# LSTM with a mixture-of-experts block on one Trainium2 core: tiles transposed by the DMA as 16-bit pairs, and the routing cut into four chunks

## The chip, the cores and the metric

One Trainium2 chip, one of its NeuronCores. A core has five engines, each with its own instruction stream: TensorE (PE, matrix products into PSUM), VectorE (DVE), ScalarE (ACT), GpSimd (POOL) and SyncE (SP, which here only issues DMAs), and 16 DMA engines that all streams share. Each stream runs in order; the streams meet at semaphores. The metric is the device time in microseconds (us) of one launch; smaller is better.

## The reference

`x` is (32, 128, 128): 32 sequences, 128 time steps, 128 features. An LSTM runs over the 128 steps, then a block with a shared expert and 8 routed experts (the best 2 of 8 for each row) works on all 4096 rows:

```python
def step(carry, xw_t):                      # 128 times, one after the other
    a = xw_t + prev_h @ Wh                  # 32 x 128 times 128 x 512
    ...
    next_c = f * prev_c + i * g
    next_h = o * jnp.tanh(next_c)
...
normed = hidden * rsqrt(mean(hidden**2) + 1e-08) * norm_weight
shared = maximum(normed @ sw1 + sb1, 0) @ sw2 + sb2          # 128 -> 512 -> 128
probs = sigmoid(normed @ router_w.T)                         # 8 experts
scores, idx = top_k(probs, 2);  w = scores / (sum(scores) + 1e-06)
h  = maximum(einsum('td,edh->teh', normed, ew1) + eb1, 0)
eo = einsum('teh,eho->teo', h, ew2) + eb2
x  = x + shared + sum over the two chosen experts of w * eo
```

## The kernel before

All engines walk through one plan of numbered **steps** (class `Plan`, lines 93 to 156). Steps 0 to 127 each hold one LSTM time step; later steps hold only expert work. A step is only an order in each engine's stream, no clock: nothing waits for its number. In every LSTM step PE adds 12 small matmuls to a gate bank (L872), ACT takes the tanh of the gates (L512), DVE forms the cell (L797, L800), ACT takes its tanh (L521), and DVE writes the new state `h_a`, `hs`, `h_b` (L805 to L808), for which the next step's matmuls wait.

Four LSTM steps give a **group**: 128 rows of the hidden state. In a step that divides by four (a row step) PE turns the group's `hs` around into `misc_ps` and adds the router products (`rows`, L886), ACT sums the squares (L518), POOL makes the factor `rms` (L454, L456), and in the step behind it ACT writes the normed rows `x_row` in 32 bits (L530). Its semaphore `misc_read` frees `misc_ps` for PE's next use of it.

The 32 groups are cut into **chunks** (`CHUNKS`, L24: 8, 6, 8, 8 and 2 groups). When a chunk's groups are there, DVE ranks the experts and works out each row's place (`route`, at `PLAN.compare` and `PLAN.count`), POOL scatters each row twice into `x_sorted` in DRAM by indirect DMA (L466, two for each group), so that rows of one expert stand together in tiles of 128, and SP loads the tiles back. A chunk of n groups takes 2n + 7 tiles, since each expert's last tile may be partly empty. `x_sorted` is filled with zeros beforehand (L388, five DMAs issued before the first step).

A tile is a **unit** of expert work, and four make a **quad**. SP loads a routed quad into `x_in` (L409); PE transposes its four tiles into `turn_ps` (`turn`, L921) and reads the expert numbers into a register; ACT and DVE split the result into two 16-bit halves `x_hi` (L501) and `x_lo` (L766). Shared quads are transposed straight from `x_row`. A unit's first layer is 13 matmuls (L949 to L954), ACT's relu is L507, its second layer is 5 (L967, L969, which runs as 8). `PLAN.unit_at` puts one unit into a step. DVE takes a finished quad off PSUM (L774, L777), SP stores it to `eo_sorted` (L398). When a chunk's quads are all stored, POOL gathers two rows for each row of a group (L478, two indirect DMAs, one group in a step, `PLAN.gather`), DVE adds them in (`final`, L786, L788), and SP writes the result (L403). POOL's stream in a step is: `rms` if it is a row step, then a scatter, then a gather.

Of the kernel before, what the change touches and what calls it, by code (L numbers as in the profile page):

```python
# [23 lines left out]
CHUNKS = (8, 6, 8, 8, 2)  # L24
# [20 lines left out]
GIVEN = N + 1 + E  # L45
GATE_ROW = 7
# [15 lines left out]
XR_SLOTS, EO_SLOTS, G_SLOTS, H_SLOTS = 3, 2, 4, 3  # L62
# [22 lines left out]
class Quad:  # L85


    def __init__(self, ready, chunk, first, units):
        self.ready, self.chunk, self.first, self.units = ready, chunk, first, units
        self.shared = chunk is None  # L90


class Plan:


    def __init__(self):
        self.compare, self.count, self.place = {}, {}, {}
        self.scatter = {}
        quads = [Quad(max(GS * QU * (q + 1) + 2, W1_AT + 5), None, QU * q, QU) for q in range(G // QU)]
# [11 lines left out]
        free, last = 0, -2  # L111
        self.unit_at, self.second_at, self.turn_at, self.out_at = {}, {}, {}, {}
        n = 0
        for i, q in enumerate(quads):
            q.i = i
            q.turn = max(q.ready, free - 2, last + 2)
            last = q.turn
            self.turn_at[q.turn] = q
            first = max(q.turn + 2, free)
# [5 lines left out]
            free = first + q.units  # L125
            q.out = free + 1
            self.out_at[q.out] = q
        self.units = n
        self.load = {}
        for i, q in enumerate([q for q in quads if not q.shared]):  # L130
            q.r = i
            q.word = sum(quads_in(c) for c in range(q.chunk)) + q.first // QU
            before = [p for p in quads if not p.shared][i - XR_SLOTS] if i >= XR_SLOTS else None
            at = max(self.scatter[first_group(q.chunk) + CHUNKS[q.chunk] - 1] + 1, before.turn + 1 if before else 0)
            self.load.setdefault(at, []).append(q)
        for i, q in enumerate([q for q in quads if q.shared]):
            q.s = i
        self.routed = [q for q in quads if not q.shared]
# [16 lines left out]
    def loads_before(self, slot, i):  # L155
        return sum(q.r % XR_SLOTS == slot for q in self.routed[:i])
# [14 lines left out]
def turns_x(s):  # L171
    g = s // GS + 2
    return g if s % GS == 2 and g < G else None
# [8 lines left out]
class Uses:  # L182


    def __init__(self):
        self.order = []
        for s in range(PLAN.end):
            if turns_rows(s) is not None:
                self.order.append(("rows", turns_rows(s)))
            if turns_x(s) is not None:  # L190
                self.order.append(("x", turns_x(s)))
            for c in range(NC):
                if PLAN.count[c] == s:
                    self.order.append(("counts", c))

# [16 lines left out]
def adaln_ffn_kernel(nc, x, cond, Wx, Wh, b, nw, rw, sw1, sb1, sw2, sb2, ew1, eb1, ew2, eb2, out):  # L212
    ctx = ExitStack()
    with ctx:  # L214
# [14 lines left out]
        x_row = sb("x_row", [128, G, D])  # L229
# [19 lines left out]
        zeros = sb("zeros", [128, D])  # L249
# [45 lines left out]
        x_in = [sb(f"x_in{i}", [128, QU, D]) for i in range(XR_SLOTS)]  # L295
        x_hi = [sb(f"x_hi{i}", [128, QU * 128], F16) for i in range(2)]
        x_lo = [sb(f"x_lo{i}", [128, QU * 128], F16) for i in range(2)]
# [5 lines left out]
        z_ps = [ps(f"z_ps{i}") for i in range(2)]  # L303
        eo_ps = [ps(f"eo_ps{i}") for i in range(2)]
        turn_ps = ps("turn_ps")
# [3 lines left out]
        x_sorted = [nc.dram_tensor(f"x_sorted{i}", (tiles(i) * 128, D), F32, kind="Internal").ap() for i in range(NC)]  # L309
# [24 lines left out]
        s_x_in = [sem(f"x_in_dma{i}") for i in range(XR_SLOTS)]  # L334
        s_turned, s_hi, s_lo = sem("quad_turned"), sem("x_hi_done"), sem("x_lo_done")
# [20 lines left out]
        def _(sp):  # L356
# [30 lines left out]
            for c in range(NC):  # L387
                sp.dma_start(x_sorted[c].rearrange("(u p) d -> p u d", p=128),  # L388
                             zeros[:, :].unsqueeze(1).broadcast_to([128, tiles(c), D])).then_inc(s_zeroed[c], 16)
# [3 lines left out]
            for s in range(PLAN.end):  # L393
                if s in PLAN.out_at and not PLAN.out_at[s].shared:
# [19 lines left out]
        def _(pool):  # L414
# [14 lines left out]
            nc.gpsimd.memset(eps_rms[:, :], EPS_RMS * D * H_SCALE * H_SCALE)  # L429
# [18 lines left out]
            for s in range(PLAN.end):  # L448
# [8 lines left out]
                for g in range(G):  # L457
                    if PLAN.scatter[g] == s:
# [6 lines left out]
                        for w in range(2):  # L465
                            pool.indirect_dma_start(x_sorted[c][:, :], bass.IndirectOffsetOnAxis(place[c][:, w, j:j + 1], 0),  # L466
                                                    x_row[:, g, :], None).then_inc(s_scatter[c], 16)
# [14 lines left out]
        def _(act):  # L482
# [14 lines left out]
            nc.scalar.copy(x_t[1][:, :], turn_ps[:, 0:128]).then_inc(s_xt01, 1)  # L497

            def quad_hi(q):
                act.wait_ge(s_turned, q.i + 1)  # L500
                nc.scalar.activation(x_hi[q.i % 2][:, 0:q.units * 128], turn_ps[:, 0:q.units * 128], ACT.Copy, scale=X_SCALE).then_inc(s_hi, 1)  # L501
# [525 lines left out]
```

## Time and profile before

| | us |
|---|---|
| median of 3 runs | 492.99 |
| lowest, highest | 492.51, 493.21 |
| the profiled execution | 491.17 |
| its span in the trace | 489.4 |

| engine | busy, share of the span |
|---|---|
| PE matmul | 418.2 us, 85% |
| DVE | 251.5 us, 51% |
| ACT | 222.5 us, 45% |
| POOL | 154.0 us, 31% |

These shares are averages over three stages that have different limits: LSTM steps that hold no unit, LSTM steps that hold one, and the tail with units alone. The limits of each are read from its own rows. The profiled execution is 1.8 us shorter than the median; a sum made from the trace is made against 491.17.

### The profile page before, as it was taken

Reading aid. Unit: us, or ns where it says so; the run is one execution under the profiler, and the core shown is the slowest. Engines: PE = TensorE matmul, PEld = TensorE weight load, DVE = VectorE, ACT = ScalarE, POOL = GpSimd, SP = SyncE. Lnnn points to the kernel's source line nnn. Section 1 sums busy time; section 2 is a strip of 40 time slices with the busy share of each in tenths; the row PEclk is TensorE's granted clock in tenths of the full one; section 3 lists DMA queues with packets and bytes.
Section 4 is the critical chain, followed back from the end, with each engine's and each line's share of the span. In section 5 each row is a group of like instructions: output and inputs, shape, how many; then the busy total and the mean of one; then the engine's idle time right before and its main releaser. Section 6 shows DMA issues by size and latency. Waiting matters only on the chain. (4 is left out here: it accounts for less than half of the span.)

```text
span 489.4 us, 14518 instructions
## 1 busy us (share of the span) xinstructions
PE 418.2 (85%) x5001; PEld 367.2 (75%) x5001; DVE 251.5 (51%) x1138; ACT 222.5 (45%) x616; POOL 154.0 (31%) x246
## 2 busy tenths in 40 slices
PE   4666695695699999999999999999999799999950
PEld 3445594584489889999988999888879678888850
DVE  5676857775346654454786445644845143111331
ACT  2335765453355555555544555555543223333310
POOL 4001001107500064014721767300037772000751
PEclk9999986595579999999999999999999899999985
DMA  5579720001211113102311223220012333221241
GB/s 176 188 208 289 217 68 2 0 2 45 75 46 34 40 62 94 45 24 61 92 52 30 66 84 114 67 68 24 23 40 94 115 100 101 65 60 40 76 118 28
DMA packets 57948, 38.32 MB, mean 78 GB/s; under 512 B 3443, under 2 KB 54423, under 8 KB 57882
## 3 DMA queue, kind: packets, MB, share of 16 engines
q1 hardware_dynamic: 53498, 28.48, 20.0%
q0 software_dynamic: 4096, 8.40, 5.8%
q8 instruction: 46, 0.75, 0.7%
q10 hardware_dynamic: 288, 0.52, 0.3%
q14 instruction: 20, 0.16, 0.1%
HBM read 18.12 MB, written 19.27 MB: 76 GB/s over the span
## 5 line engine op out<-in xcount | busy, mean ns | idle before, releaser
L969 PE MATMUL eo_ps<-w,h 128*128 (+1 forms) x1048 | 149.4, 286 | 0.0
L969 PEld LDWEIGHTS eo_ps<-w,h 128*128 128x128 f32 x1048 | 128.2, 193 | 2.5 <-issue 0.3
L507 ACT ACTIVATE h<-z_ps,z_unit 128x512 f32<-128x512 f32 x131 | 89.5, 683 | 64.4 <-PE z_ps L954 61.3
L954 PE MATMUL z_ps<-x_hi,w 128*128 128x128 f16 x524 | 101.9, 223 | 0.0
L952 PE MATMUL z_ps<-x_hi,w 128*128 128x128 f16 x524 | 101.6, 223 | 0.1
L953 PE MATMUL z_ps<-x_lo,w 128*128 128x128 f16 x524 | 100.6, 221 | 0.0
L512 ACT ACTIVATE gates<-gate_ps,unit 128x128 f32<-128x128 f32 x128 | 47.0, 367 | 86.4 <-PE gate_ps L872 81.3
L478 POOL DMA_INDIRECT got<-eo_sorted,place x64 | 61.1, 955 | 72.9 <-DMA eo_sorted<-eo_sb 51.9
L797 DVE SCALAR_TENSOR_TENSOR uv<-gates 128x64 f32<-128x64 f32 x128 | 28.6, 224 | 100.8 <-ACT gates L512 99.9
L454 POOL TENSOR_TENSOR sum_eps<-sum_sq,eps_rms 128x1 f32<-128x1 f32 x32 | 6.9, 215 | 230.4 <-ACT square L518 230.2
L872 PEld LDWEIGHTS gate_ps<-h_a,wh_parts 128*128 128x128 f16 x1016 | 42.0, 100 | 45.2 <-DVE h_a L805 42.8
L872 PE MATMUL gate_ps<-h_a,wh_parts 128*128 128x32 f16 x1016 | 47.0, 181 | 31.9 <-DVE h_a L805 31.8
L466 POOL DMA_INDIRECT x_sorted<-x_row,place x64 | 62.2, 972 | 18.8 <-issue 18.8
L832 PE MATMUL gate_ps<-x_t,wx 128*128 128x128 f32 x256 | 62.7, 337 | 0.0
L953 PEld LDWEIGHTS z_ps<-x_lo,w 128*128 (+1 forms) x524 | 52.1, 100 | 13.9 <-issue 1.5
L521 ACT ACTIVATE tanh_c<-gates 128x32 f32<-128x32 f32 x128 | 29.3, 229 | 70.5 <-DVE gates L800 69.8
L952 PEld LDWEIGHTS z_ps<-x_hi,w 128*128 (+1 forms) x524 | 51.4, 98 | 3.7 <-issue 0.2
L949 PE MATMUL z_ps<-picks,bias 96*128 96x512 bf16 x131 | 51.0, 389 | 3.3 <-DVE x_lo L766 2.4
L954 PEld LDWEIGHTS z_ps<-x_hi,w 128*128 (+1 forms) x524 | 51.5, 98 | 2.0 <-issue 0.3
L832 PEld LDWEIGHTS gate_ps<-x_t,wx 128*128 128x128 f32 x256 | 51.3, 237 | 1.8
L766 DVE SCALAR_TENSOR_TENSOR x_lo<-turn_ps,x_hi 128x512 f16<-128x512 f32 (+1 forms) x34 | 22.8, 670 | 32.4 <-ACT x_hi L501 32.4
L805 DVE TENSOR_TENSOR h_a<-o_scaled,tanh_c 128x32 f16<-128x32 f32 x128 | 24.6, 192 | 25.9 <-ACT tanh_c L521 25.2
(157 smaller groups left out, 550.1 us busy)
## 6 DMA issues: line engine op xcount, KB each, us to landing
x_in<-x_sorted SPq DMA_DIRECT2D x21, 256.0 KB, 2.9
eo_sorted<-eo_sb SPq DMA_DIRECT2D x21, 256.0 KB
x_sorted<-zeros SPq DMA_DIRECT2D x3, 1472.0 KB, 11.9
x_all<-in_x_dram SPq DMA_DIRECT2D x32, 64.0 KB
w_raw<-in_L_ffn_ew_dram SPq DMA_DIRECT2D x2, 1024.0 KB, 7.8
w<-in_L_ffn_ew_dram SPq DMA_DIRECT2D x4, 512.0 KB, 7.3
out_dram<-x_all SPq DMA_DIRECT2D x32, 64.0 KB
x_sorted<-zeros SPq DMA_DIRECT2D x1, 1216.0 KB, 12.5
```

What stands on the lines that cost most here:

```text
L466: pool.indirect_dma_start(x_sorted[c][:, :], bass.IndirectOffsetOnAxis(place[c][:, w, j:j + 1], 0), x_row[:, g, :], None).then_inc(s_scatt ...
L478: pool.indirect_dma_start(got[g % G_SLOTS][:, w, :], None, eo_sorted[c][:, :], bass.IndirectOffsetOnAxis(place[c][:, w, j:j + 1], 0)).then ...
L507: nc.scalar.activation(h[u % H_SLOTS][:, :], z_ps[u % 2][:, :], ACT.Relu, scale=z_unit[:, 0:1]).then_inc(s_relu, 1)
L512: nc.scalar.activation(gates[s % 2][:, 0:GATES, :], gate_ps[(s // GS) % 2][:, :].rearrange("p (g t n) -> p g t n", g=GATES, n=N)[:, :, s % ...
L521: nc.scalar.activation(tanh_c[:, :], gates[(s + 1) % 2][:, GATES, :], ACT.Tanh, scale=0.5).then_inc(s_tanh_c, 1)
L832: nc.tensor.matmul(gate_ps[g % 2][:, k * 128:(k + 1) * 128], wx[:, k * D:(k + 1) * D], x_t[g % 2][:, :], start=False, stop=False, skip_gro ...
L872: last = nc.tensor.matmul(bank[:, c0:c0 + N], wh_parts[:, w, k * D:(k + 1) * D], state[:, cols], start=False, stop=(s % GS == GS - 1), ski ...
L949: nc.tensor.matmul(z[:, :], bias[:, e, :], picks[:, :, :].rearrange("p k c -> p (k c)"), start=True, stop=False, skip_group_check=True)
L952: nc.tensor.matmul(out_k, w1[:, 0, k, e, :], x_hi[q.i % 2][:, cols], start=False, stop=False, skip_group_check=True)
L953: nc.tensor.matmul(out_k, w1[:, 0, k, e, :], x_lo[q.i % 2][:, cols], start=False, stop=False, skip_group_check=True)
L954: last = nc.tensor.matmul(out_k, w1[:, 1, k, e, :], x_hi[q.i % 2][:, cols], start=False, stop=(k == KT - 1), skip_group_check=True)
L969: last = nc.tensor.matmul(eo, h[u % H_SLOTS][:, k * 128:(k + 1) * 128], w2[:, k, e, :], start=False, stop=(k == KT - 1), skip_group_check= ...
```

## The change

- `CHUNKS` becomes 10, 12, 8 and 2. A chunk's tiles are 2n + 7, so there are 27, 31, 23 and 11, and with the 32 shared ones 124 units where 131 stood.
- `x_row` holds two 16-bit halves. ACT writes the high half at the place of the old write, now ahead of the relu in its step, DVE the low half in the same step, and `misc_read` comes from DVE. The scale 2^9 goes into `rms`, by way of the constants of the squares and the router.
- PE's transposes of quads, `turn_ps`, `x_hi` and `x_lo` are gone. A routed quad comes from `x_sorted`, whose rows are now 256 16-bit numbers (512 bytes as before), by one DMA transpose into `x_parts` (three buffers). A shared quad is first stored from `x_row` to a new DRAM buffer `x_rows`, two steps later brought back by such a DMA transpose, and its first unit comes three steps after that.
- The expert numbers are read into PE's register at the head of a quad's first unit. `z_ps` has three buffers instead of two.
- A group's transpose of `x` for the gates moves from s % 4 == 2 to s % 4 == 3, behind `counts`.
- Scatters skip row steps. The zero fills are written at steps 24, 30, 36 and 42 of SP's stream.

By the plans: before, the steps below 128 without a unit are 0 to 21, 26 to 35 and 40 to 51 (44 of them); now 0 to 22, 27 to 38, 43 to 54, 59 to 63, 99 to 102 and 107 to 114 (64). From step 127 on there are 48 units before and 61 now. Scatters of the second chunk stand at steps 95 to 110 and gathers of the first at 94 to 103; before, the gathers of the first chunk stood at 82 to 88 and scatters at 64 to 69 and 96 to 103.

```diff
-CHUNKS = (8, 6, 8, 8, 2)
+CHUNKS = (10, 12, 8, 2)
+LOAD_STEPS = 3
+ZERO_AT = [24, 30, 36, 42]
...
-            self.count[c] = end + (5 if late else 7)
+            self.count[c] = end + (5 if late else 6)
+            at = self.count[c]
             for i in range(CHUNKS[c]):
-                self.scatter[first_group(c) + i] = self.count[c] + 1 + i
-            ready = self.count[c] + CHUNKS[c] + 3
+                at += 2 if (at + 1) % GS == 0 and at + 1 < T else 1
+                self.scatter[first_group(c) + i] = at
+            ready = at + 2
...
+                if s in PLAN.keep:
+                    q = PLAN.keep[s]
+                    sp.wait_ge(s_misc_read, MISC.of("rows", q.first + q.units - 1) + 1)
+                    sp.dma_start(x_rows[q.first * 128:(q.first + q.units) * 128, :].rearrange("(u p) d -> p u d", p=128),
+                                 x_row[:, q.first:q.first + q.units, :, :].rearrange("p u k d -> p u (k d)")).then_inc(s_saved[q.s], 16)
                 for q in PLAN.load.get(s, []):
-                    sp.wait_ge(s_scatter[q.chunk], 32 * CHUNKS[q.chunk])
-                    if q.r >= XR_SLOTS:
-                        sp.wait_ge(s_turned, PLAN.routed[q.r - XR_SLOTS].i + 1)
+                    if q.shared:
+                        sp.wait_ge(s_saved[q.s], 16)
+                    else:
+                        sp.wait_ge(s_scatter[q.chunk], 32 * CHUNKS[q.chunk])
+                    if q.i >= XT_SLOTS:
+                        p = PLAN.quads[q.i - XT_SLOTS]
+                        sp.wait_ge(s_z, p.unit0 + p.units)
...
-                    sp.dma_start(x_in[q.r % XR_SLOTS][:, 0:q.units, :],
-                                 x_sorted[q.chunk][rows, :].rearrange("(u p) d -> p u d", p=128)).then_inc(s_x_in[q.r % XR_SLOTS], 16)
+                    source = x_rows if q.shared else x_sorted[q.chunk]
+                    sp.dma_start_transpose(x_parts[q.i % XT_SLOTS][:, :, 0:q.units * 128], source[rows, :]).then_inc(s_parts[q.i % XT_SLOTS], 16)
...
-                if s - 1 in PLAN.turn_at:
-                    quad_hi(PLAN.turn_at[s - 1])
+                g = turns_rows(s - 1)
+                if g is not None:
+                    act.wait_ge(s_rms, g + 1)
+                    act.wait_ge(s_raw, g + 1)
+                    nc.scalar.mul(x_row[:, g, 0, :], misc_ps[:, 0:D], rms[:, g:g + 1]).then_inc(s_hi, 1)
...
-                if s - 1 in PLAN.turn_at:
-                    quad_lo(PLAN.turn_at[s - 1])
+                g = turns_rows(s - 1)
+                if g is not None:
+                    dve.wait_ge(s_hi, g + 1)
+                    nc.vector.scalar_tensor_tensor(x_row[:, g, 1, :], misc_ps[:, 0:D], rms[:, g:g + 1], x_row[:, g, 0, :],
+                                                   ALU.mult, ALU.subtract).then_inc(s_misc_read, 1)
```

POOL's stream between two row steps where gathers stand. In the kernel before, these are the gathers of the first chunk (`got` is the buffer gathered into, `eo_sorted0` the chunk's results):

```order
L454 TENSOR_TENSOR sum_eps<-sum_sq,eps_rms 128x1 [waits squares_summed]
L456 TENSOR_TENSOR rms<-sum_eps,minus_half 128x1 [waits eps_added]
L478 DMA got2<-eo_sorted0,place0 128x128 x2
L478 DMA got3<-eo_sorted0,place0 128x128 x2
L478 DMA got0<-eo_sorted0,place0 128x128 [waits final_added]
L478 DMA got0<-eo_sorted0,place0 128x128
L478 DMA got1<-eo_sorted0,place0 128x128 [waits final_added]
L478 DMA got1<-eo_sorted0,place0 128x128
L454 TENSOR_TENSOR sum_eps<-sum_sq,eps_rms 128x1 [waits squares_summed]
```

Four groups are gathered between two factors, 8 indirect DMAs. In the changed kernel, from the factor of row step 96 on (and, from the factor of row step 100 on, once more in the same way):

```order
L469 TENSOR_TENSOR rms<-sum_eps,minus_half 128x1 [waits eps_added]
L491 DMA got2<-eo_sorted0,place0 128x128 x2
L479 DMA x_sorted1<-x_row,place1 3968x256 [waits misc_read]
L479 DMA x_sorted1<-x_row,place1 3968x256
L491 DMA got3<-eo_sorted0,place0 128x128 x2
L479 DMA x_sorted1<-x_row,place1 3968x256 [waits misc_read]
L479 DMA x_sorted1<-x_row,place1 3968x256
L491 DMA got0<-eo_sorted0,place0 128x128 [waits final_added]
L491 DMA got0<-eo_sorted0,place0 128x128
L479 DMA x_sorted1<-x_row,place1 3968x256 [waits misc_read]
L479 DMA x_sorted1<-x_row,place1 3968x256
L491 DMA got1<-eo_sorted0,place0 128x128 [waits final_added]
```

With the last row's partner that is 4 gathers and 3 scatters between two factors, 14 indirect DMAs where 8 stood.

PE's stream where one routed quad ends and the next begins, in the tail. Before:

```order
L969 MATMUL eo_ps<-w,h 128x128
L921 MATMUL turn_ps<-ident,x_in 128x128 [waits x_in_dma1,x_lo_done]
L921 MATMUL turn_ps<-ident,x_in 128x128 x2
L925 TENSOR_LOAD experts [waits experts_done]
L925 ISA x2
L949 REGISTER_ALU [waits relu_done]
```

The changed kernel:

```order
L964 MATMUL eo_ps<-w,h 128x128
L930 TENSOR_LOAD experts [waits experts_done,x_parts_dma0]
L930 ISA x2
L944 REGISTER_ALU [waits relu_done]
L944 ISA
L944 MATMUL z_ps<-picks,bias 128x512
```

The transposes are gone, and the register load stands alone between the quads.

## Rows read from the trace of the kernel before

**Rows 1.** Windows: core, engine busy us (count), granted clock, DMA share, GB/s.

```profile
21.03:37.45 16.42, 11.23 (x123) 8.30 (x122) 12.90 (x59) 6.65 (x26) 1.52 (x4) 1.00 0.80 225
178.04:223.88 45.84, 45.84 (x617) 42.44 (x617) 21.03 (x108) 24.82 (x73) 11.89 (x18) 1.00 0.20 61
404.00:440.00 36.00, 35.96 (x368) 31.67 (x367) 6.99 (x13) 13.28 (x20) 2.37 (x3) 1.00 0.26 76
```

**Rows 2.** Timeline of ACT: start, us, line; gates of steps 4, 12, 66, 82, 127.

```profile
21.03 0.37 ACT L512 ACTIVATE gates<-gate_ps,unit 128x128 f32<-128x128 f32 x1 [0.94 <-PE gate_ps L872]
...
37.45 0.37 ACT L512 ACTIVATE gates<-gate_ps,unit 128x128 f32<-128x128 f32 x1 [0.93 <-PE gate_ps L872]
...
178.04 0.37 ACT L512 ACTIVATE gates<-gate_ps,unit 128x128 f32<-128x128 f32 x1 [0.28 <-PE gate_ps L872]
...
223.88 0.37 ACT L512 ACTIVATE gates<-gate_ps,unit 128x128 f32<-128x128 f32 x1 [0.71 <-PE gate_ps L872]
...
356.26 0.37 ACT L512 ACTIVATE gates<-gate_ps,unit 128x128 f32<-128x128 f32 x1 [0.79 <-PE gate_ps L872]
```

**Rows 3.** Timeline of ACT in the tail: relus around the tail's pause, and the last.

```profile
384.83 0.69 ACT L507 ACTIVATE h<-z_ps,z_unit 128x512 f32<-128x512 f32 x1 [1.21 <-PE z_ps L954]
391.09 0.69 ACT L507 ACTIVATE h<-z_ps,z_unit 128x512 f32<-128x512 f32 x1 [1.20 <-PE z_ps L954]
...
469.75 0.69 ACT L507 ACTIVATE h<-z_ps,z_unit 128x512 f32<-128x512 f32 x1 [1.46 <-PE z_ps L954]
```

**Rows 4.** Timeline of PE: first matmuls of shared units, then of routed units, one turn.

```profile
373.83 0.38 PE L949 MATMUL z_ps<-picks,bias 96*128 96x512 bf16 x1
...
375.73 0.38 PE L949 MATMUL z_ps<-picks,bias 96*128 96x512 bf16 x1
...
405.00 0.38 PE L949 MATMUL z_ps<-picks,bias 96*128 96x512 bf16 x1
...
409.20 0.60 PE L921 MATMUL turn_ps<-ident,x_in 128*128 128x128 f32 x4
409.70 0.39 PE L949 MATMUL z_ps<-picks,bias 96*128 96x512 bf16 x1
...
411.96 0.38 PE L949 MATMUL z_ps<-picks,bias 96*128 96x512 bf16 x1
```

**Rows 5.** Timeline of POOL: the last scatter ahead of step 48's factor, and the factor.

```profile
129.70 0.95 POOL L466 DMA_INDIRECT x_sorted<-x_row,place  x1 [0.30 <-issue]
...
130.96 0.57 POOL L456 TENSOR_TENSOR rms<-sum_eps,minus_half 128x1 f32<-128x1 f32 x1
```

**Rows 6.** Timeline of ACT: the write in step 49; gates of steps 49, 50, 52, 53.

```profile
127.21 0.37 ACT L512 ACTIVATE gates<-gate_ps,unit 128x128 f32<-128x128 f32 x1 [0.94 <-PE gate_ps L872]
...
131.56 0.37 ACT L530 ACTIVATE x_row<-misc_ps,rms 128x128 f32<-128x128 f32 x1 [3.23 <-POOL rms L456]
...
132.01 0.36 ACT L512 ACTIVATE gates<-gate_ps,unit 128x128 f32<-128x128 f32 x1
...
136.21 0.37 ACT L512 ACTIVATE gates<-gate_ps,unit 128x128 f32<-128x128 f32 x1 [0.45 <-PE gate_ps L872]
...
139.63 0.37 ACT L512 ACTIVATE gates<-gate_ps,unit 128x128 f32<-128x128 f32 x1 [0.49 <-PE gate_ps L872]
```

**Rows 7.** Timeline of POOL: pitch of gathers in the LSTM phase.

```profile
236.06 0.94 POOL L478 DMA_INDIRECT got<-eo_sorted,place  x1 [0.30 <-issue]
237.31 1.04 POOL L478 DMA_INDIRECT got<-eo_sorted,place  x1 [0.30 <-issue]
```

**Rows 8.** Windows of 2 us: clock falls and rises around steps 46 and 53.

```profile
112.00:114.00 2.00, 0.95 (x18) 0.72 (x16) 1.31 (x7) 0.75 (x3) 1.39 (x3) 0.60 0.13 45
...
138.00:140.00 2.00, 2.00 (x25) 1.63 (x24) 0.00 (x0) 1.05 (x2) 0.00 (x0) 0.58 0.00 0
```

**Rows 9.** DMA issues: out, in, queue, count, KB each, median us to landing.

```profile
x_in<-x_sorted SPq DMA_DIRECT2D x21, 256.0 KB, 2.9
...
x_sorted<-zeros SPq DMA_DIRECT2D x3, 1472.0 KB, 11.9
```

More of the change, by code:

```diff
@@ L85, with __init__ @@
 class Quad:
-    def __init__(self, ready, chunk, first, units):
-        self.ready, self.chunk, self.first, self.units = ready, chunk, first, units
+    def __init__(self, begin, chunk, first, units):
+        self.begin, self.ready = begin, begin + LOAD_STEPS
+        self.chunk, self.first, self.units = chunk, first, units
         self.shared = chunk is None
@@ L98, in __init__ @@
         self.scatter = {}
-        quads = [Quad(max(GS * QU * (q + 1) + 2, W1_AT + 5), None, QU * q, QU) for q in range(G // QU)]
+        quads = [Quad(max(GS * QU * (q + 1) + 4, W1_AT + 4), None, QU * q, QU) for q in range(G // QU)]
         for c in range(NC):
@@ L110, in __init__ @@
         self.quads = quads
-        free, last = 0, -2
-        self.unit_at, self.second_at, self.turn_at, self.out_at = {}, {}, {}, {}
+        free = 0
+        self.unit_at, self.second_at, self.out_at = {}, {}, {}
+        self.load, self.keep = {}, {}
         n = 0
@@ L115, in __init__ @@
             q.i = i
[L116 to L119, printed above, removed]
+            first = max(q.ready, free)
             q.unit0 = n
@@ L124, in __init__ @@
             n += q.units
-            free = first + q.units
+            q.first_at, free = first, first + q.units
             q.out = free + 1
             self.out_at[q.out] = q
+            begin = q.begin
+            if i >= XT_SLOTS:
+                begin = max(begin, quads[i - XT_SLOTS].first_at + quads[i - XT_SLOTS].units)
+            self.load.setdefault(begin, []).append(q)
         self.units = n
-        self.load = {}
         for i, q in enumerate([q for q in quads if not q.shared]):
@@ L132, in __init__ @@
             q.word = sum(quads_in(c) for c in range(q.chunk)) + q.first // QU
-            before = [p for p in quads if not p.shared][i - XR_SLOTS] if i >= XR_SLOTS else None
-            at = max(self.scatter[first_group(q.chunk) + CHUNKS[q.chunk] - 1] + 1, before.turn + 1 if before else 0)
-            self.load.setdefault(at, []).append(q)
         for i, q in enumerate([q for q in quads if q.shared]):
             q.s = i
+            self.keep[GS * (q.first + q.units) + 2] = q
         self.routed = [q for q in quads if not q.shared]
@@ L155, in loads_before @@
     def loads_before(self, slot, i):
-        return sum(q.r % XR_SLOTS == slot for q in self.routed[:i])
+        return sum(q.i % XT_SLOTS == slot for q in self.quads[:i])
 PLAN = Plan()
@@ L172, in turns_x @@
     g = s // GS + 2
-    return g if s % GS == 2 and g < G else None
+    return g if s % GS == 3 and g < G else None
 def primes(s):
@@ L194, in __init__ @@
                     self.order.append(("counts", c))
+            if turns_x(s) is not None:
+                self.order.append(("x", turns_x(s)))
     def of(self, name, i):
@@ L293, in adaln_ffn_kernel @@
         experts = sb("experts", [1, sum(quads_in(c) for c in range(NC))], I32)
[L295 to L297 removed]
+        x_parts = [sb(f"x_parts{i}", [128, 2, QU * 128], F16) for i in range(XT_SLOTS)]
         h = [sb(f"h{i}", [128, HID]) for i in range(H_SLOTS)]
@@ L496, in _ @@
             act.wait_ge(s_setup_ps, 4)
[L497 to L501, printed above, removed]
+            nc.scalar.copy(x_t[1][:, :], z_ps[0][:, 0:128]).then_inc(s_xt01, 1)
             def relu(q, j):
@@ L908, in _ @@
             packed = {}
-            def turn(q):
-                source = x_row[:, q.first:q.first + q.units, :] if q.shared else x_in[q.r % XR_SLOTS]
-                wait(pe, s_lo, q.i)
-                if q.i == 0:
-                    pe.wait_ge(s_w1_unit, 1)
-                if q.shared:
-                    pe.wait_ge(s_misc_read, MISC.of("rows", q.first + q.units - 1) + 1)
-                else:
-                    slot = q.r % XR_SLOTS
-                    pe.wait_ge(s_x_in[slot], 16 * PLAN.loads_before(slot, q.r + 1))
-                for j in range(q.units):
-                    last = nc.tensor.transpose(turn_ps[:, j * 128:(j + 1) * 128], source[:, j, :], ident[:, :])
-                last.then_inc(s_turned, 1)
-                if not q.shared:
-                    pe.wait_ge(s_experts, q.chunk + 1)
-                    packed[q.i] = nc.tensor.value_load(experts[0:1, q.word:q.word + 1], min_val=0, max_val=8 ** QU - 1)
             def expert_of(q, j):
@@ L936, in layer1 @@
                 if j == 0:
-                    pe.wait_ge(s_lo, q.i + 1)
+                    slot = q.i % XT_SLOTS
+                    pe.wait_ge(s_parts[slot], 16 * PLAN.loads_before(slot, q.i + 1))
+                    if not q.shared:
+                        pe.wait_ge(s_experts, q.chunk + 1)
+                        packed[q.i] = nc.tensor.value_load(experts[0:1, q.word:q.word + 1], min_val=0, max_val=8 ** QU - 1)
                 if u == 0:
+                    pe.wait_ge(s_w1_unit, W1_UNITS)
                     pe.wait_ge(s_w1_lo, 1)
@@ L977, in _ @@
                     rows(turns_rows(s))
-                if turns_x(s) is not None:
-                    turn_x(turns_x(s))
                 for c in range(NC):
@@ L982, in _ @@
                         counts(c)
+                if turns_x(s) is not None:
+                    turn_x(turns_x(s))
                 if s in PLAN.unit_at:
```

63 lines of the change are left out of this document (27 added, 36 removed).

## The prediction

> **What bounds the kernel now.** The windows come first, since the shares of the page mix three stages. In the first stage a step holds no unit. From the gates of step 4 to those of step 12 the timeline of ACT has 21.03 to 37.45, so 16.42 us for 8 steps or 2.05 a step [rows 2], while PE is busy 11.23 of 16.42 [rows 1]: here the chain from gates to state and back sets the pace, and PE has room. I call these bare steps. In the second stage a step holds a unit. From the gates of step 66 to those of step 82 it takes 45.84 us, 2.87 a step [rows 2], and PE is busy for all 45.84 [rows 1]: PE is the bound. In the third, the tail, PE is busy 35.96 of 36.00 us [rows 1]. The LSTM phase ends with the gates of step 127 at 356.26 [rows 2], the last relu starts at 469.75 [rows 3], so the tail takes 113.5, and 19.6 us from there to the end of the span (489.4) are the last quad's store, gather and output, which the change leaves as they are.
>
> Then the timeline of POOL, since ACT waits for its factor. An indirect DMA shows 0.95 us busy but is followed by the next after 1.25 (236.06 to 237.31 [rows 7]); a scatter has the same busy time and the same 0.30 us gap [rows 5]. A group, gathered or scattered, thus costs POOL 2.5 us, more than a bare step. Once in the trace POOL was late: the factor of step 48 came only at 130.96, behind the scatter of 129.70 [rows 5], ACT's write stood 3.23 us idle for it, and the gates of steps 49 and 50 stand 4.80 us apart (127.21, 132.01) instead of 2.05 [rows 6]. The recurrence stops when POOL is late by more than about one step.
>
> **The change, LSTM phase.** (a) 84 of the steps 0 to 127 hold a unit before, 64 after: 20 become bare, at 2.87 - 2.05 = 0.82 each: -16.4.
>
> (b) The 16 quads left there lose their transposes. From the turn's start to the next matmul is 0.50 us (409.20 to 409.70 [rows 4]); times 16 is 8.0, a little of which lay in steps where PE had room. I take -6 (bounds -4 and -8). ACT's and DVE's splitting goes too, hidden under PE, as is what DVE and ACT get in its place.
>
> (c) PE's clock. Around step 46, after the few units of steps 36 to 39, the granted clock fell (0.60 of full speed in the window 112 to 114), and it came back only at 138 to 140 [rows 8], after unit work had begun at step 52. The gates of steps 52 and 53 are 3.42 us apart (136.21, 139.63 [rows 6]); a first unit step has no second layer and at full clock would stay near 2.3, an estimate from 2.05 and 2.87. So a restart costs 1.1. Unit work restarts from idle PE at steps 36 and 52 before, at 39, 55, 64, 103 and 115 after: three more, +3.3 (bounds 0 and 8).
>
> (d) The new scatter steps skip row steps, which removes the stall at step 49: 4.80 - 2.05 = -2.7. Three scatters and a factor are 3 x 2.5 + 1 = 8.5 us against four bare steps, 8.2, so chunk 0 stays just in time.
>
> (e) Ranking 12 groups at once makes DVE's operations longer in three neighbouring steps, ranking four chunks instead of five saves some: +1.5 as a guess, bounds 0 and 3.
>
> Without POOL this is -16.4 - 6 + 3.3 - 2.7 + 1.5 = -20.3.
>
> (f) **POOL in steps 96 to 107.** The first chunk is now ready for its gathers (94 to 103) when the second starts its scatters (95 to 110). Between the factor of row step 96 and that of row step 100 POOL's stream has four gathers and three scatters: 7 groups x 2.5 = 17.6, and about 1.0 for the factor itself: 18.6 us. ACT needs those factors in steps 97 and 101, four steps apart: two with a unit (2.75 without turns) and two bare, 9.6 us, and POOL comes into it with about 1.1 us to spare. ACT stands for 18.6 - 10.7 = 7.9 us. From the factor of 100 to that of 104 it is again 18.6, against steps 101 to 104, of which two hold a unit and one of these restarts: 10.7. Another 7.9. From 104 to 108 only three scatters are left, 8.5, which fit. Nobody can cover this: the recurrence is behind ACT, PE's units in steps 99 to 102 and 107 to 114 are absent, and `misc_read` comes later still, so PE waits as well. Sum +15.8; bounds 8 (one of the two stalls hides) and 20.
>
> LSTM phase: -20.3 + 15.8 = -4.5.
>
> **The tail.** It has 61 units now, 8 shared and 53 routed. Shared units follow each other in 1.90 us (373.83 to 375.73 [rows 4]). For routed ones, 405.00 to 409.20 is two units, 2.10 each [rows 4]. Quads' heads keep the register load, now with no transpose in front of it; the first unit behind a turn took 411.96 - 409.70 = 2.26, 0.16 over 2.10, and I take 0.2 for each of 14 routed quads (bounds 0 and 0.6). 8 x 1.90 + 53 x 2.10 + 14 x 0.2 = 129.3, and 0.5 for counts and routing that still fall here: 129.8. Against 113.5 this is +16.3. In the 113.5 is a pause that goes: the relus of 384.83 and 391.09 are 6.3 apart [rows 3], because the late chunk's scatters, back to back on POOL, were not done. The new plan puts that chunk's first quad at step 154, 20 steps behind its last scatter, so the pause is not in the 129.8.
>
> **The DMA transposes.** None is in this trace. The nearest row is the load that each replaces, the same 256 KB in 2.9 us to landing [rows 9]. The farthest DMA row is 11.9 us for 1472 KB of zeros [rows 9]. The low bound is 2.9, the high one 11.9; I take 4, near the row with the same bytes, with room for halves of 256 bytes. In the tail a load is issued two quads, 17 us, ahead; hidden. For a shared quad the store (2.9) and the transpose (4) have five bare steps, 10.3 us; hidden too. The zero fills have no wait of their own, so two of them, 3.7 MB, go out right behind the first shared load, and the third ahead of the second one; the queue has time for both at 4 us.
>
> A rule speaks against this edit. The Trainium skill, VectorE: DVE Perf Modes, section "The three transpose paths", puts a 128x128 16-bit transpose at 1309 ns by DMA and 390 ns by TensorE. A tile quad is eight such blocks, so by that rule, an estimate, 10.5 us a quad if they run one after the other; the sum would then be the second rival's.
>
> **Sum.** -4.5 + 16.3 = +11.8. 491.17 + 11.8 = 503.0 for a profiled execution; the median of before lies 1.8 above its profiled execution, so 504.8, which I forecast: 2.4% slower. Differences under about 0.2% (1 us) can't be told from none.
>
> **Rivals.** *POOL's lag never reaches the recurrence.* Then (f) is gone and the time is 504.8 - 15.8 = 489.0, faster. For it: POOL is busy for 31% of the span only, and in the trace it held up ACT for long just once. Against: the two windows between row steps hold 18.6 us of work and are no average. If gathers or scatters cost POOL under 1.4 us a group it would hold; every row says 2.5. Chance 0.14.
>
> *DMA transposes hold the queue.* In the tail a routed quad takes PE 4 x 2.10 + 0.2 = 8.6 us. Its store and other traffic take some 1.4 of the DMA engines, so from 7.2 us for a transpose PE waits on `x_parts`. At the high row, 11.9, each of the 16 quads of the tail costs 4.7 more, +75, 580. At 10, 45 more: 550. That mechanism is what the rule above would make of the kernel. For it: nothing in this trace shows a transpose. Against: the bytes are those of a 2.9 us load. Chance 0.13 for anything over 522.
>
> *The shared quads come late.* If store and transpose together need over 10.3 us, because zero fills are ahead of them in the queue or a transpose takes 8, the first units at steps 23, 39, 55 and 103, and the routed one at 64 or 115, stop PE in its order and the recurrence with it. At 2 us each for five of them +10: 515. Chance 0.13 for 511 to 522.
>
> **How the numbers follow.** The forecast's own case, 497 to 511 by the bounds of (b), (c), (f) and the register load, gets 0.60. The first rival has 0.14, the third 0.13, the second 0.13. The range runs from 489, the first rival's value, to 520: it holds the forecast's case, half of the first rival and nearly all of the third, some 0.79. Faster than 492.0: 0.13. Within 0.2%: 0.02. Slower: 0.85.
>
> **What would show it.** Right: in the timeline of ACT two waits of 6 to 10 us for POOL's factor in steps 101 and 105, and none elsewhere over 2; gates of step 127 near 352; a tail of about 130 us with PE busy throughout, routed units 2.1 apart and no pause; DMA transposes landing in under 5 us. Wrong: waits of PE on `x_parts` in the tail (the second rival), a first unit of a shared quad that stands on `x_parts` (the third), or row steps 100 and 104 at the usual distance (the first). What would upset the sum most is a transpose that lands in over 8 us.

## The result, and the profile after

| | before | after |
|---|---|---|
| median of the launches, us | 492.98 (4 runs) | 505.57 (4 runs) |
| lowest, highest | 492.51, 493.21 | 504.65, 506.74 |
| span of the profiled execution | 489.4 | 505.0 |
| gates of step 127 | 356.26 | 354.74 |
| last relu | 469.75 | 485.67 |

The changed kernel takes 1.0258 times as long (95% interval 1.0231 to 1.0285), 12.6 us more. The two profiled executions are further apart than the medians, 505.0 - 489.4 = 15.6 us: the one of before was a little shorter than its median, the one of the changed kernel (506.74 as a launch) is the longest of the four. In them, the LSTM phase is 1.5 us shorter, the tail 17.4 us longer (485.67 - 354.74 = 130.9 against 113.5), and the end behind the last relu has 19.3 us where 19.6 stood.

The two waits that were forecast are in the timeline of ACT. These are the writes of steps 101 and 105 (start, duration, operation, idle time and what ended it):

```profile
278.63 0.37 ACT L535 ACTIVATE x_row<-misc_ps,rms 128x128 f16<-128x128 f32 x1 [8.21 <-POOL rms L469]
...
297.44 0.37 ACT L535 ACTIVATE x_row<-misc_ps,rms 128x128 f16<-128x128 f32 x1 [8.27 <-POOL rms L469]
```

They answer to the one late write of [rows 6]. From the factor ahead of the first write to the factor ahead of the second, this is POOL's timeline, its middle left out:

```profile
278.02 0.58 POOL L469 TENSOR_TENSOR rms<-sum_eps,minus_half 128x1 f32<-128x1 f32 x1
278.79 1.00 POOL L491 DMA_INDIRECT got<-eo_sorted,place  x1 [0.19 <-issue]
280.10 0.95 POOL L491 DMA_INDIRECT got<-eo_sorted,place  x1 [0.30 <-issue]
281.35 1.01 POOL L479 DMA_INDIRECT x_sorted<-x_row,place  x1 [0.30 <-issue]
...
295.57 0.97 POOL L491 DMA_INDIRECT got<-eo_sorted,place  x1 [0.30 <-issue]
296.56 0.20 POOL L467 TENSOR_TENSOR sum_eps<-sum_sq,eps_rms 128x1 f32<-128x1 f32 x1
296.84 0.56 POOL L469 TENSOR_TENSOR rms<-sum_eps,minus_half 128x1 f32<-128x1 f32 x1
```

Factor to factor it is 296.84 - 278.02 = 18.8 us for 14 indirect DMAs, without a hole beyond the 0.30 us behind each: the sum in the prediction had 18.6. In the page of the profile, POOL is busy for only 31% of the span in both kernels, so this can't be seen there.

POOL's lag reaches the recurrence on a second way too. DVE adds a gathered group in (`final`) ahead of the cell of the same step, and in steps 101 and 105 the gather has not landed yet:

```profile
269.06 0.35 DVE L789 SCALAR_TENSOR_TENSOR x_all<-got,share,x_all 128x128 f32<-128x128 f32 x1 [1.15 <-DMA got<-eo_sorted,place]
...
287.80 0.35 DVE L789 SCALAR_TENSOR_TENSOR x_all<-got,share,x_all 128x128 f32<-128x128 f32 x1 [1.59 <-DMA got<-eo_sorted,place]
```

Waits over the whole execution (engine and line, waited for, us in total, times, longest):

```profile
PEld gate_ps L878 <- DVE h_a L808: 76.1, 64, 9.3
...
DVE x_row L821 <- ACT x_row L535: 16.9, 3, 8.1
ACT x_row L535 <- POOL rms L469: 16.5, 2, 8.3
...
PE z_ps L944 <- issue: 5.2, 18, 1.0
```

The chain runs from POOL over ACT and DVE to PE, whose weight loads (PEld) stand up to 9.3 us for a state. The last line is as good as new (before it was 0.2 us, once): PE idle in front of a unit's first matmul, with nothing to wait for but its own stream. Nowhere does PE wait for `x_parts`.

The transposes in the list of DMA issues (out, in, queue, count, median us to landing), which answer to [rows 9]:

```profile
x_parts<-x_sorted SPq DMA_TRANSPOSE x24, 3.6
...
x_parts<-x_rows SPq DMA_TRANSPOSE x8, 3.9
```

One issue holds SP for 1.2 us. And PE's timeline in the tail, the first matmuls of six routed units one behind the other, which answers to [rows 4]:

```profile
426.28 0.38 PE L944 MATMUL z_ps<-picks,bias 96*128 96x512 bf16 x1
...
428.77 0.39 PE L944 MATMUL z_ps<-picks,bias 96*128 96x512 bf16 x1 [0.17 <-issue]
...
431.14 0.38 PE L944 MATMUL z_ps<-picks,bias 96*128 96x512 bf16 x1
...
433.23 0.38 PE L944 MATMUL z_ps<-picks,bias 96*128 96x512 bf16 x1
...
435.18 0.38 PE L944 MATMUL z_ps<-picks,bias 96*128 96x512 bf16 x1
...
437.69 0.39 PE L944 MATMUL z_ps<-picks,bias 96*128 96x512 bf16 x1 [0.24 <-issue]
```

A new quad begins at 428.77 and at 437.69: 8.92 us, where the prediction had 8.6. Inside the quad two units follow in 2.09 and 1.95; ahead of and behind its head (its first unit) it is 2.49 and 2.37. In the kernel before, the quad that begins at 409.70 [rows 4] is followed by the next at

```profile
418.73 0.39 PE L949 MATMUL z_ps<-picks,bias 96*128 96x512 bf16 x1
```

so it took 9.03 with its turn. In the tail a removed turn gained 0.1 us and not 0.4.

### The profile page after: what moved, and what is told of

Same layout as the page of the kernel before. It is cut to its first block, busy times and chain, and to the rows that moved or that the text cites. A ratio compares the mean times of both kernels' runs of the same rounds, so it can differ in the third digit from the quotient of the medians.

```text
span 505.0 us, 13739 instructions
## 1 busy us (share of the span) xinstructions
PE 404.3 (80%) x4715; PEld 348.5 (69%) x4715; DVE 235.6 (47%) x1108; ACT 202.5 (40%) x575; POOL 154.7 (31%) x258
## 4 chain that ended last, share of the span: by engine, by line
PE 59%; DVE 16%; ACT 9%; issue 7%; POOL 6%; DMA 1%; POOLq 0%; DVEq 0%; ACTq 0%
PE eo_ps L964 21%; PE gate_ps L878 8%; PE z_ps L947 6%; PE z_ps L944 6%; PE z_ps L949 5%; PE z_ps L948 5%; POOL got L491 4%; ACT gates L521 4%; DVE uv L800 3%; ACT tanh_c L530 3%; DVE gates L803 3%; DVE h_a L808 2%; POOL x_sorted L479 2%; PE eo_ps L962 2%; PE gate_ps L838 2%
## 5 line engine op out<-in xcount | busy, mean ns | idle before, releaser
L964 PE MATMUL eo_ps<-w,h 128*128 (+1 forms) x992 | 142.4, 287 | 0.0
L516 ACT ACTIVATE h<-z_ps,z_unit 128x512 f32<-128x512 f32 x124 | 84.8, 683 | 102.8 <-PE z_ps L949 100.4
L964 PEld LDWEIGHTS eo_ps<-w,h 128*128 128x128 f32 x992 | 122.2, 194 | 2.5 <-issue 0.2
L947 PE MATMUL z_ps<-x_parts,w 128*128 128x128 f16 x496 | 97.5, 227 | 0.0
L949 PE MATMUL z_ps<-x_parts,w 128*128 128x128 f16 x496 | 97.5, 226 | 0.0
L948 PE MATMUL z_ps<-x_parts,w 128*128 128x128 f16 x496 | 96.6, 225 | 0.0
L878 PEld LDWEIGHTS gate_ps<-h_a,wh_parts 128*128 128x128 f16 x1016 | 40.9, 101 | 78.4 <-DVE h_a L808 76.1
L838 PE MATMUL gate_ps<-x_t,wx 128*128 128x128 f32 x256 | 68.1, 360 | 0.0
L948 PEld LDWEIGHTS z_ps<-x_parts,w 128*128 (+1 forms) x496 | 50.4, 102 | 14.5 <-issue 2.9
L838 PEld LDWEIGHTS gate_ps<-x_t,wx 128*128 128x128 f32 x256 | 54.7, 252 | 1.8
L944 PE MATMUL z_ps<-picks,bias 96*128 96x512 bf16 x124 | 49.6, 400 | 5.5 <-issue 5.2
L947 PEld LDWEIGHTS z_ps<-x_parts,w 128*128 (+1 forms) x496 | 49.7, 100 | 3.0 <-issue 0.2
L949 PEld LDWEIGHTS z_ps<-x_parts,w 128*128 (+1 forms) x496 | 49.9, 101 | 1.4
L780 DVE COPY eo_sb<-eo_ps 128x512 f32<-128x512 f32 (+1 forms) x24 | 15.9, 664 | 74.2 <-PE eo_ps L964 74.2
```

Of the source, the lines that this page charges most:

```text
L516: nc.scalar.activation(h[u % H_SLOTS][:, :], z_ps[u % Z_SLOTS][:, :], ACT.Relu, scale=z_unit[:, 0:1]).then_inc(s_relu, 1)
L838: nc.tensor.matmul(gate_ps[g % 2][:, k * 128:(k + 1) * 128], wx[:, k * D:(k + 1) * D], x_t[g % 2][:, :], start=False, stop=False, skip_gro ...
L878: last = nc.tensor.matmul(bank[:, c0:c0 + N], wh_parts[:, w, k * D:(k + 1) * D], state[:, cols], start=False, stop=(s % GS == GS - 1), ski ...
L944: nc.tensor.matmul(z[:, :], bias[:, e, :], picks[:, :, :].rearrange("p k c -> p (k c)"), start=True, stop=False, skip_group_check=True)
L947: nc.tensor.matmul(out_k, w1[:, 0, k, e, :], parts[:, 0, cols], start=False, stop=False, skip_group_check=True)
L948: nc.tensor.matmul(out_k, w1[:, 0, k, e, :], parts[:, 1, cols], start=False, stop=False, skip_group_check=True)
```

## The experiments

Eleven kernels ran, each timed against the kernel before in the same session, whose median there was 493.3.

**1. The gathers moved away from the scatters.** Those of steps 95 to 103 now stand at steps 111 to 119:

```diff
                 at = max(done + 2, last + 1, shared - 3)
+                while at < T and any(self.scatter[first_group(k)] <= at <= self.scatter[first_group(k) + CHUNKS[k] - 1] for k in range(NC)):
+                    at += 1
```

> The changed kernel, with nine of the ten gathers of the first chunk moved from steps 95 to 103 to steps 111 to 119, behind the second chunk's scatters. Theory A (POOL's stream holds more between two row steps than the steps last, and the factor comes late): the two waits of 8.2 us at steps 101 and 105 go, and nothing takes their place; 488 to 491. Theory B (the recurrence stops there for something else, the second chunk's scatters, its shared quad or the DMA transposes, and POOL is only the last to arrive): the stops stay or reappear at 111 to 119; 499 to 506.

487.98 us, ratio 0.9896 (0.9872 to 0.9920): 17.6 less than the changed kernel and faster than the kernel before. ACT never waits for the factor, and DVE's longest wait for ACT's write is 0.7 us. The gates of step 127 stand at 335.32, 19.4 earlier, and from there to the last relu (466.43) it takes 131.1, against 130.9 in the changed kernel. Theory A. These are the gates of steps 101 and 102, in the changed kernel and then here:

```profile
267.58 0.37 ACT L521 ACTIVATE gates<-gate_ps,unit 128x128 f32<-128x128 f32 x1 [0.91 <-PE gate_ps L878]
...
279.09 0.36 ACT L521 ACTIVATE gates<-gate_ps,unit 128x128 f32<-128x128 f32 x1
```

```profile
267.70 0.37 ACT L523 ACTIVATE gates<-gate_ps,unit 128x128 f32<-128x128 f32 x1 [0.91 <-PE gate_ps L880]
...
269.73 0.37 ACT L523 ACTIVATE gates<-gate_ps,unit 128x128 f32<-128x128 f32 x1 [0.47 <-PE gate_ps L880]
```

11.51 us against 2.03. From step 105 to 106 it is 10.93 against 2.41. These two distances alone are 9.5 + 8.5 = 18.0 of the 19.4 us.

**2. One of the two windows freed.** Only the gathers of steps 100 to 103 move, to 111 to 114:

```diff
                 at = max(done + 2, last + 1, shared - 3)
+                while 100 <= at <= 110:
+                    at += 1
```

> The changed kernel with the gathers of steps 100 to 103 moved to steps 111 to 114; those of 94 to 99 stay. Between the factors of row steps 96 and 100 POOL's stream is as it was, between those of 100 and 104 it holds three scatters only. Theory A (each overfull window stops the recurrence by itself, 8.2 us): the wait at step 101 stays at 8.2, that at step 105 is gone, 495 to 499. Theory B (the first stop is what makes the second, by shifting the streams against each other): 487 to 491, or both waits stay and the time is 503 to 506.

497.19 us, ratio 1.0089 (1.0054 to 1.0124), 8.4 less than the changed kernel. One wait is left in the waits, the other is gone:

```profile
ACT x_row L537 <- POOL rms L471: 8.3, 1, 8.3
```

With the run before, the dose fits: two overfull windows 505.6, one 497.2, none 488.0. Each is a stop of its own. By the medians the first costs 9.2 us and the second 8.4; by the gates of step 127 (335.32, 344.46, 354.74) it is 9.1 and 10.3. ACT's wait is 8.2 to 8.3 in each, and DVE's wait for the gather comes on top.

**3. The two halves of the change apart.** The changed kernel with the old chunks, and the kernel before with the new ones:

```diff
-CHUNKS = (10, 12, 8, 2)
+CHUNKS = (8, 6, 8, 8, 2)
...
-ZERO_AT = [24, 30, 36, 42]
+ZERO_AT = [24, 30, 36, 42, 48]
```

> The changed kernel with the five chunks of before (8, 6, 8, 8, 2); the zero fills stand at steps 24, 30, 36, 42 and 48. 131 units again; gathers and scatters of neighbouring chunks no longer meet. Theory A: the DMA transposes and the scatter steps are a gain by themselves (34 turns, the pause of 6.3 us in the tail, the stall of 2.7 us at step 49), so the time is 472 to 480. Theory B (the DMA transposes, their stores and the register load in front of each quad cost as much as they free): 488 to 500.

474.98 us, ratio 0.9630 (0.9606 to 0.9654).

```diff
-CHUNKS = (8, 6, 8, 8, 2)
+CHUNKS = (10, 12, 8, 2)
```

> The kernel before with the chunks 10, 12, 8, 2 and nothing else. Gathers of the first chunk at 92 to 101, scatters of the second at 96 to 107, in row steps too. Theory A: ACT waits for POOL's factor in steps 101, 105 and 109, some 6, 3 and 3 us, and the tail is 14 units longer with its turns; 508 to 518, slower than the changed kernel. Theory B (the cost of the change comes with its DMA transposes): within 5 us of the kernel before, 488 to 498.

518.4 us, ratio 1.0516 (1.0474 to 1.0558), 0.4 above what A expected. ACT waits for the factor four times:

```profile
ACT x_row L530 <- POOL rms L456: 14.5, 4, 7.2
```

Three of them are the expected ones, 7.2, 3.1 and 3.3 us where 6, 3 and 3 stood. The tail has 58 units, 10 more than in the kernel before and not 14.

| | turns on PE | DMA transposes |
|---|---|---|
| chunks 8, 6, 8, 8, 2 | 493.3 | 475.0 |
| chunks 10, 12, 8, 2 | 518.4 | 505.6 |

The DMA transposes, with the scatter steps that came with them, are worth 18.3 us under the old chunks and 12.8 under the new ones. The chunks cost 25.1 or 30.6. So the loss comes wholly from the chunks; the other half of the change is a gain.

The chunks cost more than POOL's stops: experiment 1, which has none, is still 13.0 slower than 475.0. The two timelines split this. With the old chunks the gates of step 127 are at 345.85 and the last relu at 453.22, a tail of 107.4 us for 50 units (from step 127 on); in experiment 1 it is 131.1 for 61. Eleven units more take 23.7 us, 2.15 each. The LSTM phase is shorter by 10.5 only, with 18 units fewer: 0.6 each, after the extra restarts of the clock. Seven units fewer in all do not pay for 11 that moved to where a unit is dear.

**4. Other chunks.** The first is small, so that routed units start at step 43 instead of 64, right behind the shared quad of step 39, and unit work hardly stops from there on; gathers are kept apart from scatters as in experiment 1:

```diff
-CHUNKS = (10, 12, 8, 2)
+CHUNKS = (6, 8, 8, 8, 2)
```

> The changed kernel with chunks 6, 8, 8, 8, 2 and no gathers between a chunk's first and last scatter. Expert work starts sooner (the first chunk's at step 43) and fewer units are left for the tail. Theory A (once POOL's stream fits, what counts is how many units find room beside the recurrence): 466 to 474, the fastest of these. Theory B (131 units cost more than 124 wherever they stand): not below the first of these runs, 488 or more.

470.8 us, ratio 0.9539 (0.9519 to 0.9559). 131 units, of which 48 are left from step 127 on; the tail takes 102.8 us (348.40 to 451.21). Theory A.

**5. The register load made twice.** At the head of each of the 24 routed quads, in the changed kernel:

```diff
                     if not q.shared:
                         pe.wait_ge(s_experts, q.chunk + 1)
+                        nc.tensor.value_load(experts[0:1, q.word:q.word + 1], min_val=0, max_val=8 ** QU - 1)
                         packed[q.i] = nc.tensor.value_load(experts[0:1, q.word:q.word + 1], min_val=0, max_val=8 ** QU - 1)
```

> The changed kernel with the register load of each of the 24 routed quads made twice in a row; the first result is not used. Theory A (a load with nothing queued behind which PE could work costs it 0.4 to 0.7 us, and that ate the gain of the removed turns in the tail): 24 more loads cost 10 to 17, 515 to 522. Theory B (what is missing at the quads' heads is the register arithmetic behind the load, and the load itself is nearly free): 505 to 509.

522.65 us, ratio 1.0592 (1.0563 to 1.0620): 17.1 more for 24 loads, 0.71 us each. This is 0.65 above A's range. By the traces the 14 loads of the tail cost 9.7 us (361.05 to 501.72 is 140.7 against 130.9), 0.70 each, and the 10 of the LSTM phase 6.3. PE's idle time in front of the first matmul goes from 5.2 us in 18 places to

```profile
PE z_ps L945 <- issue: 21.1, 23, 1.7
```

and one head in the tail now reads

```profile
447.24 0.38 PE L945 MATMUL z_ps<-picks,bias 96*128 96x512 bf16 x1
...
450.36 0.39 PE L945 MATMUL z_ps<-picks,bias 96*128 96x512 bf16 x1 [0.91 <-issue]
```

The Trainium skill (DMA: Bandwidth & Descriptors, "Latency and other measured facts") puts the floor of such a load at about 600 ns; the run agrees, with 0.71.

**6. The register load one step sooner.** On experiment 4's kernel, in the step ahead of the quad's first unit, between that step's first layer and its second layer:

```diff
                     layer1(*PLAN.unit_at[s])
+                    if s + 1 in PLAN.unit_at and PLAN.unit_at[s + 1][1] == 0 and not PLAN.unit_at[s + 1][0].shared:
+                        load_experts(PLAN.unit_at[s + 1][0])
...
-                    if not q.shared:
-                        pe.wait_ge(s_experts, q.chunk + 1)
-                        packed[q.i] = nc.tensor.value_load(experts[0:1, q.word:q.word + 1], min_val=0, max_val=8 ** QU - 1)
+                    if not q.shared and q.i not in packed:
+                        load_experts(q)
```

> The kernel with chunks 6, 8, 8, 8, 2 (470.8), with the register load of a routed quad moved one step up, between the two layers of the quad ahead, where quads follow each other. Theory A (PE's stream stands at that load with nothing queued on the array, which is why a removed turn gave 0.27 us and not 0.50 in the LSTM phase): 0.2 to 0.5 us come back at each of some 24 heads, 460 to 466, and PE shows no idle time in front of the bias matmul. Theory B (the load takes its time wherever it stands): within 1 us of 470.8.

468.81 us, ratio 0.9518 (0.9493 to 0.9543): 2.0 less, which is outside both ranges: short of A and more than B. The LSTM phase gained 2.4 us (gates of step 127 at 345.97 against 348.40), the tail next to nothing (102.4 against 102.8). The idle time in the tail had only moved, now in front of the second layer's first matmul:

```profile
417.31 0.23 PE L967 MATMUL eo_ps<-bias,picks 96*128 x1 [0.49 <-issue]
```

This fits a load that takes its time wherever it stands, and is hidden by the matmuls that are queued ahead of it. At the new place these are the first layer's twelve, 0.67 us, at the old one the second layer's eight, 0.99 us; the difference is about the difference of the idle times, 0.49 against some 0.2. Before the change the four transposes stood ahead of it as well, which would have covered it; no run tests that by itself.

**7. PE's clock kept up.** On experiment 1's kernel, in each LSTM step from 27 on that holds no unit, 14 matmuls whose results are not used:

```diff
+                if FILL_FROM <= s < T and s not in PLAN.unit_at:
+                    done = sum(at < s for at in PLAN.unit_at)
+                    pe.wait_ge(s_relu, done)
+                    for k in range(FILL):
+                        nc.tensor.matmul(z_ps[done % Z_SLOTS][:, 0:128], w1[:, 0, k % KT, SHARED, :], w1[:, 0, k % KT, SHARED, :],
+                                         start=True, stop=True, skip_group_check=True)
```

> The changed kernel with later gathers (488.0), with 14 more 128x128 16-bit matmuls into a free z_ps bank in every LSTM step from 27 on that holds no unit; their results are not used. They take 0.8 us at full clock, and a bare step has about 1.5 us to spare. Theory A (five restarts of unit work at half clock cost 1 to 3 us each): the granted clock is full from step 27 on and the time is 478 to 484. Theory B (the half clock hides behind the recurrence): 487 to 489; if the added matmuls delay the gates, 490 or more.

482.82 us, ratio 0.9792 (0.9766 to 0.9817), 5.2 less than experiment 1, of which the profiled executions show 3.8. The row of granted clock in 40 slices, in experiment 1 and then here:

```profile
PEclk9999997578559599999999885999999999999995
```

```profile
PEclk9999999998899899999999999999999999999995
```

The gates of step 127 come at 331.40 instead of 335.32, so 3.9 us for five restarts, 0.8 each; the tail is as it was. The steps at the restarts (39, 40, 55, 56, 64, 65, 103, 115 and 116) are 5.7 us shorter in sum, 1.1 a restart; some bare steps are longer with the added matmuls, 59, 99 and 107 by 0.4 each, which takes part of it back. Theory A.

**8. Each transpose three times.** In the changed kernel, with PE waiting for all three:

```diff
                     sp.dma_start_transpose(x_parts[q.i % XT_SLOTS][:, :, 0:q.units * 128], source[rows, :]).then_inc(s_parts[q.i % XT_SLOTS], 16)
+                    for more in x_more[q.i % XT_SLOTS]:
+                        sp.dma_start_transpose(more[:, :, 0:q.units * 128], source[rows, :]).then_inc(s_parts[q.i % XT_SLOTS], 16)
...
-                    pe.wait_ge(s_parts[slot], 16 * PLAN.loads_before(slot, q.i + 1))
+                    pe.wait_ge(s_parts[slot], 16 * (1 + MORE) * PLAN.loads_before(slot, q.i + 1))
```

> The changed kernel with each DMA transpose issued three times, twice into buffers that nobody reads, and PE waiting for all three. Theory A (a transpose of 256 KB holds the queue 1 to 2.4 us, three times that is under what a quad of the tail leaves): 505 to 509, a little for shared quads whose first unit follows five bare steps after the store. Theory B (the 3.7 us to landing are mostly time on the DMA engines, 11 us for three against 8.6 us of PE work for a quad in the tail): 540 or more, with PE waiting for x_parts in the tail.

509.22 us, ratio 1.0314 (1.0280 to 1.0349), 3.6 more than the changed kernel, 0.2 above A's range. The tail takes 131.2 us (356.94 to 488.13), as with one transpose, and PE waits for one of them only once, 0.5 us, for a shared quad. Three of them fit beside 8.9 us of PE work, so one holds the queue for less than 3 us, though alone it lands after 3.6 to 3.9.

**9. A scatter in row steps again.** With the old chunks:

```diff
-                at += 2 if (at + 1) % GS == 0 and at + 1 < T else 1
+                at += 1
```

> The changed kernel with the old five chunks (475.0), with a scatter in every step again, row steps too. Theory A (a scatter in front of a factor stops the recurrence once for each chunk scattered in bare steps, 2.7 us in the kernel before): 477 to 481. Theory B (only the first chunk meets bare steps, and quads that are ready two or three steps sooner give it back): 471 to 475.

475.62 us, ratio 0.9637 (0.9609 to 0.9665), against 474.98: no difference that these runs can tell, and between the ranges of the two theories. The edit brings the first routed quad forward too, and PE then waits for its transpose:

```profile
PE z_ps L944 <- DMA x_parts<-x_sorted: 2.4, 1, 2.4
```

ACT's wait for the factor is absent here as well. The gates of step 127 are 3.9 us later (349.75 against 345.85), with three units more ahead of them, and the tail is 2.3 shorter, with three fewer. What skipping the row steps is worth stays open; no run separated it from the quads' readiness.

**10. The best of these together.** Experiment 6's kernel with experiment 7's matmuls:

> The kernel with chunks 6, 8, 8, 8, 2 and the early register load (468.8), with 14 more matmuls in every LSTM step from 27 on without a unit, as in the run that kept the clock up. It has five restarts of unit work too (39, 71, 78, 110 are behind short pauses, 23 is before the added work). Theory A (half clock costs what it cost the other plan, 3.9 us in the LSTM phase): 464 to 467. Theory B (most of its pauses are too short for the clock to fall): 468 to 470.

466.31 us, ratio 0.9455 (0.9428 to 0.9482). It is the fastest of all, 27.0 us under the kernel before and 39.3 under the changed one. Theory A, though the added matmuls are worth only 2.5 us here, where they were worth 5.2 in experiment 7; that this plan has fewer and shorter pauses would explain it.

## Why the prediction held, and where its terms were off

The forecast was 504.8, slower by 11.8; measured are 505.57 and 12.6. The mechanism was the one named, in the steps named. That the time came within 0.8 us is in part luck. From trace to trace, +11.8 was forecast and 505.0 - 489.4 = +15.6 came: the terms below miss by 3.8 us in sum. The 1.8 us added for the median hid this, since the profiled execution of the changed kernel lies not under its median but 1.2 above it.

- **(f), POOL in steps 96 to 107: 15.8 forecast, 17.6 in the medians, 19.4 in the gates of step 127** (experiment 1). ACT's two waits are 8.2 and 8.3, against 7.9 each; an indirect DMA came every 1.29 us and not every 1.25. What the sum left out is DVE's wait for the late gather, 1.15 and 1.59 us, ahead of the cell in the same two steps. The half clock at the restart of step 103 (granted 0.50 from 278 to 282) adds nothing to it: the gates of steps 103, 104 and 105 are 2.85 and 3.09 us apart, and in experiment 1, where nothing stops, 2.85 and 3.10.
- **The LSTM phase without POOL, (a) to (e): -20.3 forecast, 335.32 - 356.26 = -20.9 measured.** Inside, (b) was too large: from the gates of step 66 to those of step 82 it now takes 44.77 us (169.98 to 214.75) for 45.84 before [rows 2]. That is 1.07 us for 16 unit steps, which held five turns before: 0.21 a turn and not the 0.50 read from [rows 4], and for all 64 unit steps -4.3, not -6. (c) had 1.1 a restart; experiment 7 shows 1.1 in the steps concerned and 0.8 net of what its own matmuls cost. Of (d), the stall is gone (the gates of steps 49 and 50 are 2.07 us apart now), but whether skipping the row steps did it is not settled (experiment 9). (e) was a guess that no run took apart.
- **The tail: +16.3 forecast, +17.4 measured.** The failed step is the price of a quad's head, taken as 0.2 us. It is 0.56. In the changed kernel's tail the 25 distances inside routed quads are 2.07 us on average, the 12 ahead of a routed quad's head that follows another 2.41, the 14 behind a head 2.29. I had read only the unit behind a head (0.16 over the others, now 0.22). The 0.34 ahead of it I put at nothing: there stands the register load, 0.71 us when nothing covers it (experiment 5), and in the trace of before the turn stood in front of it. The sum held in spite of it since a unit inside a quad takes 2.07 and not 2.10, and since the last unit counts only up to its relu, 1.1 us and not 2.10. The pause of [rows 3] is gone, as forecast.
- **The DMA transposes: 4 us to landing assumed, 3.6 and 3.9 measured in the median**, and hidden, for shared quads too. Three transposes of eight blocks pass in under 8.9 us (experiment 8). The 10.5 us a quad, an estimate from the 1309 ns a block of the Trainium skill (VectorE: DVE Perf Modes, "The three transpose paths"), did not hold here as a time on the queue.

**The rivals.** *POOL's lag never reaches the recurrence*: false; its price was near, 489.0 against 487.98 for the kernel in which it doesn't. *DMA transposes hold the queue*: false by experiment 8, with more than a factor of two in hand. *The shared quads come late*: false, PE never waits for `x_parts`.

## What to carry to other kernels

An engine that is idle two thirds of the time can still set the pace, when its stream mixes long jobs nobody is waiting for with a short one that everybody is. Add up what stands between two of the short ones, with the pitch at which the engine issues (1.29 us here, not the 0.96 shown as busy), and compare it with the time between the two moments of need. Look, too, for every other consumer of the long jobs: here DVE stood for the late gathers. And before an operation is removed, look at what it covers: the price of the operation behind it, read while it was covered, is no longer its price.

## What the runs showed that was not expected

- A register load of PE costs 0.71 us when nothing is queued on the array (24 loads, 17.1 us), and moving it between two layers only moves the idle time of the tail.
- A unit costs 2.15 us in the tail but 0.6 to 0.8 beside the recurrence, so 131 units well placed beat 124 by 13.0 us or more.
- 14 matmuls of no use in each idle LSTM step made the kernel 5.2 us faster, while the granted clock hardly fell any more.
- POOL's overfull stream stopped the recurrence at two places in the same step: ACT's write (8.2 us) and, ahead of it, DVE's addition of a gather that had not landed (1.15 and 1.59 us).
